# Graph convolutions and a routed expert layer on one core: the late routing spread over four octs, each quad combined over three, the last batch's odd masks on ScalarE, and unread products in TensorE's order

## What was changed

- GpSimd makes no masks for the last batch (batch 7). ScalarE makes its odd ones, each by two instructions, Square of (a-1) and Relu of (1-that); VectorE makes two of its even ones later in its order.
- The gating choice and ranks of batch 5 leave step 8 for the slots of the experts' phase; there routing now spans four octs (EARLY = 4) and stands at later slots: group 2 is placed in slots 16 to 22 and not 8 to 11, group 3 in slots 25 to 27 and not 16 to 18.
- x1 is written to DRAM (8 x 512 KB) and read back for each quad (16 x 256 KB). Before, ScalarE rebuilt it from the normed rows. The kept means and deviations go.
- The combine of a quad is spread over three octs with two buffers each for yc and uc; ScalarE norms all four tiles of it and VectorE none.
- TensorE gets products of ones that nothing reads: 16 and 12 ahead of step 0, 6 behind each of the four pairs in step 8.
- The first weight copies stand in step 8, and expert numbers are loaded for two octs at once.

```diff
--- before.py
+++ after.py
...
-        yc = xh1[:, 0:QT, :]
-        uc = xh1[:, QT:2 * QT, :]
+        yc = [xh1[:, 0:QT, :], xT[:, 0:QT * H].rearrange("p (t d) -> p t d", d=H)]
+        uc = [xh1[:, QT:2 * QT, :], xb[:, 0:QT, :]]
...
-        EARLY = 3
+        EARLY = 4
...
-                wait(sp, pool_mask, b * PAIRS + p - 1 - FIRST)
+                wait(sp, pool_mask, min(b * PAIRS + p - 1, (NB - 1) * PAIRS) - FIRST)
+                if b == NB - 1:
+                    wait(sp, act_mask, p - 1)
...
+            def keep_x1(b):
+
+                sp.wait_ge(dve_h, pair_no(1, b + 1, PAIRS - 1) + 1)
+                sp.dma_start(x1_d[:, b * T:(b + 1) * T, :], x1b[:]).then_inc(x1_kept, 16)
+
+            def x1_load(c):
+
+                wait(sp, dve_out, c - 1)
+                if c < 2:
+                    sp.wait_ge(x1_kept, 16 * NB)
+                sp.dma_start(uc[c % 2], x1_d[:, c * QT:(c + 1) * QT, :]).then_inc(x1_in[c % 2], 16)
...
+                if b > 2:
+                    keep_x1(b - 3)
...
+            keep_x1(NB - 3)
...
-            sp.wait_ge(pool_mask, NB * PAIRS - FIRST)
+            sp.wait_ge(act_mask, PAIRS)
+            keep_x1(NB - 2)
...
-            keep(NB - 2)
...
-                    out_store(o - C0, u)
+                    out_store(o - C0 - 2, u)
+                    x1_load(o - C0)
...
             arrived(0)
-            for q in range(3):
+            for q in range(2):
                 xs_load(q, 0, q % 2)
+            keep(NB - 2)
+            xs_load(2, 0, 0)
             keep(NB - 1)
+            keep_x1(NB - 1)
...
-                for p in range(FIRST if b == 0 else 0, PAIRS):
-                    mask_odd(b, p, b % 2)
-                    if b == NB - 1:
-                        scatter(0, range(6 + p, 7 + p))
-            scatter(0, range(6 + PAIRS, KSEL * T))
+                if b < NB - 1:
+                    for p in range(FIRST if b == 0 else 0, PAIRS):
+                        mask_odd(b, p, b % 2)
+            scatter(0, range(6, KSEL * T))
             for b in range(1, NB):
                 scatter(b, range(KSEL * T))
...
+            def keep_busy(count, bank):
+
+                for n in range(count):
+                    nc.tensor.matmul(TR[:, bank, :].rearrange("p (k d) -> p k d", d=P), onesb[:],
+                                     onesb[:].unsqueeze(1).broadcast_to([P, QT, P]), start=True, stop=True)
...
+                    elif b < NB - 1:
+                        pe.wait_ge(pool_mask, b * PAIRS + p + 1 - FIRST)
                     else:
-                        pe.wait_ge(pool_mask, b * PAIRS + p + 1 - FIRST)
+                        pe.wait_ge(act_mask, p + 1)
...
+                    if not conv1:
+                        if p == 2:
+                            pe.wait_ge(dve_zlo, NB * 4)
+                        keep_busy(6, 1 if p < 2 else 0)
...
+            keep_busy(16, 1)
...
+            keep_busy(12, 1)
...
             def routing(s):
 
-                if s == 3:
+                if s == 4:
+                    ranks(NB - 3, NPLACED)
+                if s == 6:
+                    pe.wait_ge(act_yT, NB * 2 - 2)
+                    gate(NB - 2)
+                if s == 7:
                     pe.wait_ge(act_xh2, (NB - 1) * T + QT)
                     transposes(xn2, 0, 2, pe_yT)
-                if s == 5:
+                if s == 10:
                     pe.wait_ge(act_xh2, NB * T)
                     pe.wait_ge(act_yT, NB * 2 - 1)
                     transposes(xn2, 1, 2, pe_yT)
+                if s == 13:
                     ranks(NB - 2, NPLACED)
-                if s == 8 and NG == NPLACED + 2:
+                if s == 15:
                     counts(NPLACED)
-                if s == 9:
-                    wait(pe, dve_cnt, NG - 1)
+                if s == 17:
+                    pe.wait_ge(dve_cnt, NG - 1)
                     gate(NB - 1)
-                if s == 13:
+                if s == 22:
                     ranks(NB - 1, NG - 1)
-                if s == 15:
+                if s == 24:
                     counts(NG - 1)
 
...
+                    before[:] = experts_before(o * OCT)
+                ex = before[o % 2 * OCT:]
                 for r in range(OCT):
...
+            def mask_square(b, p, parity):
+
+                act.wait_ge(adj_in[p % 2], b * 32 + (p // 2 + 1) * 16)
+                act.wait_ge(pe_ag, pair_no(1, b - 1, p) + 1)
+                nc.scalar.activation(mask[parity][:, 2 * p + 1, :, :], adj_st[:, p % 2, :, P:2 * P], ACT.Square,
+                                     bias=neg1[:, 0:1]).then_inc(act_sq, 1)
+
+            def mask_relu(p, parity):
+
+                act.wait_ge(act_sq, p + 1)
+                m = mask[parity][:, 2 * p + 1, :, :]
+                nc.scalar.activation(m, m.bitcast(f32), ACT.Relu, scale=-1.0, bias=one[:, 0:1]).then_inc(act_mask, 1)
 
...
+                    if at == NB - 1 and p == 0:
+                        mask_square(i, 3, i % 2)
+                        mask_relu(3, i % 2)
...
+                    if p == 2 and not conv1:
+                        act.wait_ge(pack_in, 16 * (2 + FH))
+                        nc.scalar.activation(pack[:, :, B1C:B1C + FH], b1c[:], ACT.Copy).then_inc(act_pack, 1)
...
+                    if at == NB - 2 and p > 0:
+                        mask_square(i + 1, p - 1, 1 - i % 2)
+                        mask_relu(p - 1, 1 - i % 2)
...
-            def combine(c):
-
-                wait(act, dve_out, c)
-                for t in range(QT):
-                    nc.scalar.activation(uc[:, t, :], xhat2[:, bass.ds(c * QT + t, 1), :].rearrange("p o d -> p (o d)"),
-                                         ACT.Identity, scale=std2[:, bass.ds(c * QT + t, 1)],
-                                         bias=mean2[:, bass.ds(c * QT + t, 1)]).then_inc(act_x1c, 1)
...
+            GATED = {0: (0,), 1: (1,), 2: (2, 3), 3: (4, 5), 4: (6, 7)}
+            NORMED = {5: (0,), 6: (1,), 7: (2, 3)}
...
-                    if quad is not None and r == 0:
-                        gated(*quad)
-                    if quad is not None and r == 3:
-                        combine(quad[0])
-                    if quad is not None and r == 6:
-                        combine_norm(quad[0])
+                    if o >= C0 and r in GATED:
+                        gated(o - C0, GATED[r])
+                    if o > C0 and r == 1:
+                        combine_rstd(o - C0 - 1)
+                    if o > C0 and r in NORMED:
+                        combine_norm(o - C0 - 1, NORMED[r])
...
+            def first_copies():
+
+                dve.wait_ge(dve_tiles, 1)
+                ex = experts_of(0, EPAD + AHEAD)
+                dve.wait_ge(act_pack, 1)
+                for r in range(AHEAD):
+                    copy_weights(r, r, ex[EPAD + r])
...
-                if conv1 and conv2:
+                if conv1 and conv2 and at < NB - 1:
                     make_mask(i, PAIRS - 1, parity)
...
-                if at > 2:
+                if 2 < at < NB:
                     choose(i - 3)
...
+                    if not conv1:
+                        first_copies()
                     elu2(i, PAIRS - 1)
                     stats2(i, PAIRS - 1)
+                if at == NB - 2:
+                    make_mask(i + 1, 2, 1 - parity)
...
             def routing(s):
 
-                if s == 2:
-                    choose_values(NB - 2)
-                if s == 3:
-                    choose_indices(NB - 2)
-                if s == 4:
-                    choose_onehot(NB - 2)
-                if s == 6:
-                    take_ranks(NB - 2)
-                if NG == NPLACED + 2:
-                    if s == 8:
-                        place_counts(NPLACED)
-                    if s in range(9, 9 + GROUPS[NPLACED]):
-                        place(B0[NPLACED] + s - 9)
-                    if s == 9 + GROUPS[NPLACED]:
-                        place_tiles(NPLACED)
-                if s == 10:
-                    choose_values(NB - 1)
-                if s == 11:
-                    choose_indices(NB - 1)
-                if s == 12:
-                    choose_onehot(NB - 1)
-                if s == 14:
-                    take_ranks(NB - 1)
+                for n, b in enumerate((NB - 3, NB - 2, NB - 1)):
+                    if s == 9 * n:
+                        choose_values(b)
+                    if s == 9 * n + 1:
+                        choose_indices(b)
+                    if s == 9 * n + 2:
+                        choose_onehot(b)
+                    if s == 9 * n + 5:
+                        take_ranks(b)
                 if s == 16:
+                    place_counts(NPLACED)
+                if s == 17:
+                    place(B0[NPLACED])
+                if s == 21:
+                    place(B0[NPLACED] + 1)
+                if s == 22:
+                    place_tiles(NPLACED)
+                if s == 25:
```

(141 more changed lines are left out.)

121 lines of the change are left out of this document (46 added, 75 removed).

## What the kernel has to compute

```python
# x: (8, 1024, 128) f32, adj: (8, 1024, 1024) int32 of 0/1
def conv(x, w_rel, w_root, b):                 # masks[1] = adj == 1; masks[0] is empty here
    out = einsum('bnd,de->bne', x, w_root) + b
    for r in range(2):
        agg = einsum('bij,bid->bjd', masks[r], x) / deg[r]
        out = out + einsum('bjd,de->bje', agg, w_rel[r])
    return out
h = elu(conv(layernorm(x), w_rel1, w_root1, b1)); h = elu(conv(h, w_rel2, w_root2, b2))
x1 = x + h
z = layernorm(x1)                              # expert layer, E = 16, F = 256, top 2
topk_vals, topk_idx = top_k(z @ gate_w + gate_b, 2); w = softmax(topk_vals)
moe = sum_k w[k] * (relu(z @ w1[e_k] + b1[e_k]) @ w2[e_k] + b2[e_k])
out = x1 + layernorm(z + moe) * gamma + beta
```

## Baseline

| What | Value |
|---|---|
| time, median of 3 (lowest, highest) | 586.14 us (584.68, 588.22) |
| profiled execution: time, span | 586.87 us, 585.1 us |
| busy: TensorE, VectorE, ScalarE, GpSimd | 468.1, 442.6, 344.9, 377.3 us |
| 270 to 280 us: granted TensorE clock | 0.50 |
| 290 to 300 us: TensorE busy, clock | 3.22 us, 0.69 |
| 350 to 370 us: TensorE, ScalarE busy, TensorE instructions | 20.00, 14.98 us, x182 |
| 450 to 470 us: TensorE, VectorE, ScalarE, GpSimd busy, TensorE instructions | 18.10, 17.81, 19.93, 15.59 us, x144 |
| 560 to 572 us: TensorE, GpSimd busy | 0.00, 8.83 us |

### Profiler output for the unedited kernel

How to read it: one execution, slowest core, us unless ns; L and a number is a source line. 1 busy time by engine, 2 the same in 40 slices (tenths; PEclk the granted TensorE clock), 3 DMA queues, 4 the chain that set the end, 5 groups by cost and what they waited for, 6 DMA issues and landing times.

```text
span 585.1 us, 13201 instructions
## 1 busy us (share of the span) xinstructions
PE 468.1 (80%) x3793; PEld 447.1 (76%) x3793; DVE 442.6 (76%) x1818; ACT 344.9 (59%) x990; POOL 377.3 (64%) x358
## 2 busy tenths in 40 slices
PE   2668989999999978998849589999998999898000
PEld 2658989999998977887848589999987888887000
DVE  4575796999998998978757664555698988899564
ACT  3132445464536324444445267777899999999543
POOL 2465554554645465777777777777777777477770
PEclk9798999999999987997959899999999999999555
DMA  8898786868686784118736256666666666664321
GB/s 197 255 321 271 268 268 236 266 240 266 217 272 214 249 283 154 60 71 264 251 103 179 89 160 183 176 196 178 180 174 186 167 182 170 171 183 122 104 66 42
DMA packets 124117, 111.66 MB, mean 191 GB/s; under 512 B 8048, under 2 KB 110736, under 8 KB 123920
## 3 DMA queue, kind: packets, MB, share of 16 engines
q1 hardware_dynamic: 114112, 93.34, 51.2%
q0 software_dynamic: 8192, 16.79, 10.1%
q10 hardware_dynamic: 1744, 0.69, 0.9%
HBM read 65.18 MB, written 37.75 MB: 176 GB/s over the span
## 4 chain that ended last, share of the span: by engine, by line
PE 30%; DVE 24%; ACT 20%; DMA 10%; issue 9%; POOL 4%; SPq 1%; DVEq 1%; POOLq 0%; ACTq 0%
PE AG L676 8%; DMA adj_st<-in_adj 8%; PE AG L508 8%; ACT hid L908 7%; PE AG L693 5%; POOL gath L451 4%; ACT gath L881 4%; DVE vv L1039 4%; DVE st L982 3%; PE TR L662 2%; ACT xn L755 2%; DVE sm L1030 2%; ACT xsT L873 2%; DVE topi L1098 2%; PE AG L510 2%
## 5 line engine op out<-in xcount | busy, mean ns | idle before, releaser
L451 POOL DMA_INDIRECT gath<-expert_outputs,pos x128 | 132.1, 1032 | 44.3 <-issue 44.0
L441 POOL DMA_INDIRECT expert_inputs<-xhat,pos x128 | 126.2, 986 | 41.1 <-issue 37.9
L676 PE MATMUL AG<-pack,hid 128*128 x768 | 123.5, 284 | 13.1 <-DVE ysb L1322 6.6
L676 PEld LDWEIGHTS AG<-pack,hid 128*128 128x128 f32 x768 | 102.1, 193 | 22.0 <-issue 21.8
L508 PE MATMUL AG<-zp,mask_even 128*128 128x258 f32 (+1 forms) x512 | 80.8, 302 | 14.3 <-DVE vv L1039 8.9
L508 PE MATMUL AG<-zp,mask_odd 128*128 128x258 f32 (+1 forms) x512 | 81.1, 303 | 6.6 <-DVE vv L1039 5.2
L508 PEld LDWEIGHTS AG<-zp,mask_even 128*128 128x128 f32 x512 | 68.9, 200 | 16.5 <-issue 15.1
L1322 DVE TENSOR_TENSOR ysb<-AG,pack 128x128 f32<-128x128 f32 x192 | 54.5, 284 | 34.8 <-PE AG L676 34.2
L793 ACT ACTIVATE ee<-vv,neg 128x256 f32<-128x256 f32 x64 | 32.6, 509 | 80.7 <-DVE vv L1039 79.8
L908 ACT ACTIVATE hid<-AG,wc 128x128 f32<-128x128 f32 x216 | 66.6, 370 | 20.0 <-PE AG L693 19.7
L508 PEld LDWEIGHTS AG<-zp,mask_odd 128*128 128x128 f32 x512 | 69.2, 200 | 8.6 <-issue 5.8
(11 more groups left out here) (147 smaller groups left out, 967.8 us busy)
## 6 DMA issues: line engine op xcount, KB each, us to landing
adj_st<-in_adj SPq DMA_DIRECT2D x32, 1024.0 KB, 6.5
expert_inputs<-zero SPq DMA_DIRECT2D x48, 256.0 KB, 8.1
xs<-expert_inputs SPq DMA_DIRECT2D x48, 256.0 KB
expert_outputs<-ysb SPq DMA_DIRECT2D x48, 256.0 KB
xhat<-in_x SPq DMA_DIRECT2D x8, 512.0 KB, 8.1
xhat<-xn SPq DMA_DIRECT2D x8, 512.0 KB, 3.4
out<-h SPq DMA_DIRECT2D x16, 256.0 KB, 2.3
xb<-xhat SPq DMA_DIRECT2D x7, 512.0 KB, 3.5
```

What stands on the lines that cost most here:

```text
L441: pool.indirect_dma_start(xs_d[g][:, :], bass.IndirectOffsetOnAxis(ap=pos[:, b, k, t:t + 1], axis=0), xhat2[:, b * T + t, :], None).then_i ...
L451: pool.indirect_dma_start(gath[c % 4][:, t * KSEL + k, :], None, y_d[g][:, :], bass.IndirectOffsetOnAxis(ap=pos[:, n // T, k, n % T:n % T ...
L676: m = nc.tensor.matmul(YB[r % 2][:, 0:H], hid[:, r % 4, half, :], pack[:, bass.ds(e, 1), W2C + half * H:W2C + (half + 1) * H] .rearrange(" ...
```

## Forecast, written ahead of the run

GpSimd's nearly unbroken indirect DMAs were taken to set the end: oct 19's store near 493 us as gathers reach group 2, the last 48 gathers (63.3 us) ending near 556, plus a 15 us tail: span 571, time 572 us, range 561 to 583.

## Measured

Slower: a run takes 1.4% more time than it did.

The changed kernel takes 594.71 us (median of 5, 592.8 to 600.2) against 586.14 us: ratio 1.0143, 95% interval [1.0107, 1.0179], slower by 1.4%. The profiled execution took 600.2 us, with a span of 598.3 us; it is the longest of the five, 5.5 us above the median, so the trace shows more of a loss (13.2 us between the two spans) than the medians do (8.6 us). The ratios in this document leave out executions over 1.5% above the fastest of the same kernel; the forms with the unread products spread widely (by 7 to 21 us), so up to four of ten of their executions are left out, their ratios lean low, and their medians stand beside the ratios.

The account below looks back on a forecast made before the run.

Parts of the forecast that it names:

- The unread products counted as nothing: TensorE's products that nothing reads: said to lie in waits for DMA, with nothing counted for them.
- 21 us of masks and waits come off GpSimd, and some 9 us reach its first gather: GpSimd before its first gather: four masks and waits go, 21 us; first gather near 386 us instead of 395.2.
- I had foreseen this wait: GpSimd, ready for batch 5 near 315 us, waits some 10 us; slot 17 comes at about 325 us.
- The phase starts 10 us earlier, as step 8 loses one gating: Start of the experts' phase: near 292 us instead of 301.7, since step 8 loses one gating.
- A combining oct takes 9.4 us instead of 10.2: Combining octs, bound by ScalarE: rebuilding x1 (1.5 us) goes, two norms (0.8 us) come, so 9.4 us each.
- the twelve octs ahead of them longer than before: Experts' phase before the combining octs: four denser early octs, then eight at 8.1 us each.
- The strongest way to the other side: Placing at slot 17 slips past 345 us, ScalarE's masks delay steps 6 and 7; gathers 4 us later, 590 us; slower 0.08.

## Afterwards

### Why the prediction was wrong

The prediction was 572 us, faster by 14 us; measured were 594.7 us, slower by 8.6 us. Its sum had four parts: the experts' phase begins at 292 us, takes 201 us to the last store of its 20th oct (oct 19), GpSimd's gathers of group 2 begin at once, and they and the tail take 78.3 us. In the profiled execution these were 316.5, 200.7, 3.1 and 78.1 us. So nearly all of the miss is the first part: the phase began 24.5 us later than forecast.

**The main cause: a wait moved into a step, and products that nothing reads.** The change moves ScalarE's wait for the experts' weights from behind step 8, the last convolution step, into it, among the exponentials, together with VectorE's first weight copies; and it puts the store of batch 6's x1, which waits for VectorE, ahead of the weight loads. So ScalarE stood until the weights landed, 6.4 us in the changed kernel's trace and 9.3 us in that of the form without the unread products. ScalarE's and VectorE's work on the last two pairs of the convolution, the placing of group 1 and the first expert product stood with it; the weights' landing is on the chain that ended last (12.34 us), and is not on it before the change. With this wait and these copies put back behind the step, the form without the unread products went from 590.96 to 583.29 us, that is by 7.7 us (ratio 1.0071 to 0.9929), and the changed kernel itself from 594.71 to 591.17 us (ratio to the kernel before 1.0143 to 1.005). The 52 unread products are the other half. Their removal alone gave 590.96 us, and with the wait out of the way they cost 591.17 - 583.29 = 7.9 us. Both out together give 583.29 us, 11.4 us below the changed kernel and 3.5 us below the kernel before by the medians (ratio 0.9929): all of the loss and a little gain. The Trainium skill says in "Perfetto Trace Analysis", section "Per-instruction lifecycle", that ScalarE, VectorE and GpSimd are strict first-in, first-out; the trace agrees, as the exponential with its input at 300.8 us ran at 305.51 us, right behind the copy that had waited.

**The unread products counted as nothing, since they lie in waits for DMA.** This step failed. In the kernel before, the 28 early ones alone, with nothing else of the change, took it from 586.76 to 590.15 us (ratio 1.0036 [1.0006, 1.0066]). In the changed kernel's trace the 24 in step 8 are through at 304.5 us, ahead of the weights' landing at 305.4 us; with the wait for the weights put back behind the step, three groups of six of them stand on the chain, 1.29 us each.

How the early 28 cost their 3.4 us is not shown. Where they stood they changed nothing: the granted clock from 20 to 40 us is 0.83 in the kernel before with and without them. In the trace of the changed kernel the clock from 80 to 100 and 160 to 180 us is 0.91 and 0.94 (1.2 GHz for part of the stretch, against 2.4 GHz throughout before), and in that of the kernel before with only the early 28 it is 0.91 in both. But a form without any products (weights' wait and masks as in the kernel before) has 0.91 in both as well, and while the first stretch has 0.91 in all five traces with the early products and in one of the five without, the second has anything from 0.91 to 1.00 with them. The clock averaged over whole executions is 0.919 in twelve with the early 28 and 0.923 in 24 without, while the forms of the changed kernel without products lie at 0.918 to 0.925. Nor can the 8.9 us by which step 6 closed later in the changed kernel's trace (246.9 against 238.0 us) be put down to them: in the five traces with the early products it closed between 240.2 and 251.0 us, in the five without between 234.3 and 241.2 us, and in three forms that do the same work up to there it closed at 240.2, 246.9 and 249.5 us. "TensorE: Matmul & The Clock Gate" of the Trainium skill says in its Part 1 that the default is the throttled clock and that activity releases it. The trace of the kernel before agrees: the first eight mask products of step 0, behind a wait of 5.4 us, take 2.06 us, those at 31.5 us take 1.20 us. The forms with the products also spread more widely (7 to 21 us between their fastest and slowest executions, 4 to 8 us without), which suggests that the cost hangs on how the waits of the steps happen to fall; that is only argued.

**21 us of masks and waits come off GpSimd, and some 9 us reach its first gather.** The 21 us were right, the path was not. GpSimd reached batch 5's scatters and then stood 18.4 us for positions that VectorE computes in slot 17 of the experts' phase. I had foreseen this wait and taken 10 us for it, with a phase that begins at 292 us. It began at 316.5 us (at 302.9 us even without the products and with the wait moved back), so that nothing of the 21 us was left: the first gather came at 412.3 us, not at 386 us. Before the change GpSimd ran almost without pauses, but its inputs were not 21 us ahead of it. Batch 5's positions, the last store of the first group's results and GpSimd's first scatter of batch 5, before:

```profile
319.13 0.17 DVE L1173 TENSOR_TENSOR pos<-sel_e,rank 128x16 int32<-128x16 f32 x1
```

```profile
387.48 0.36 SPq L350 DMA_DIRECT2D expert_outputs<-ysb  x1
```

```profile
334.11 0.96 POOL L441 DMA_INDIRECT expert_inputs<-xhat,pos  x1 [0.30 <-issue]
```

The positions were 15 us ahead, the store went out 7.7 us before the first gather at 395.18 us, and at group 2 GpSimd waited 5.6 us for results. With the masks of batch 7 put back on GpSimd, the form without products and with the wait moved back went from 583.29 to 585.76 us. So the 21 us are worth something like 2.5 us there; the intervals of the two ratios, 0.9929 [0.9902, 0.9956] and 0.9971 [0.9945, 0.9996], overlap, so that even this difference is not clear of noise.

**The phase starts 10 us earlier, as step 8 loses one gating.** This step failed by the largest amount: of the 24.5 us, 13.1 us lie between the gating of step 7 and the first expert product (24.4 us by the forecast, 34.1 us before, 37.5 us measured), 8.9 us ahead of the end of step 6 and 2.4 us in step 7. Only some 2 us of the gating's choice stood on the chain before:

```profile
279.57 0.72 DVE top L1092 x8
...
280.43 1.26 DVE topi L1098 x9
```

With it gone, and without products and moved wait, the stretch from step 7's gating to the first expert product fell from 34.1 to 32.0 us. That is 2 us, and step 7 had grown by 2.4 to 3.0 us with ScalarE's masks in its order (29.6 us before, 32.0 to 32.5 us with them, 30.6 us with the masks back on GpSimd). The move of the weights' wait into step 8 was not in the sum at all.

**A combining oct takes 9.4 us instead of 10.2.** Right: eight took 76.3 us (9.54 us each) instead of 82.1 us (10.26 us). The sum also had the twelve octs ahead of them longer than before, and that was right too: 292 to 493 us less eight at 9.4 us leaves 125.8 us, and they took 124.3 us instead of 118.1 us. So the phase as a whole was forecast, and found, no shorter than before. The first four octs, with three batches of routing instead of two, took 57.5 us instead of 53.6 us; the other eight took 8.36 us each instead of 8.07 us (I had taken 8.1). VectorE's stop for the expert numbers, now loaded for two octs at once, is not where these 0.3 us come from: it is 1.5 to 1.6 us in every other oct (first fence) against 1.0 to 1.2 us in every oct before (second fence).

```profile
389.41 0.29 DVE L1259 COPY wc<-pack 128x258 f32 x1 [1.56 <-issue]
```

```profile
378.39 0.29 DVE L1315 COPY wc<-pack 128x258 f32 x1 [1.13 <-ACT hid L908]
```

**The strongest way to the other side** was to be placing behind 345 us with masks that hold up the steps, for 590 us. Its first half came true almost to the microsecond (batch 5's scatters went out at 344.99 us), but for another reason: slot 17 came 28.5 us behind the start of the phase, where I had taken 33 us, and the phase was late.

**Left open:** by what mechanism the early 28 products cost their 3.4 us; how the cost of all 52 divides between them and the 24 of step 8, which no run takes out alone; where the 0.3 us in each of octs 4 to 11 come from.

### What to carry to other kernels

An engine without pauses in the trace is not the only bound if its inputs are ready only a little ahead of it (here 15 us for batch 5's positions and less for the results, where 21 us came off); before its saving is counted, work out when the engines upstream would have them ready. A wait for a large load belongs behind the last instruction that does not need it: placed among the work of ScalarE, which runs in order, it held all that stood behind it, and moving it cost 7.7 us without the unread products and 3.5 us with them. Products that only keep the clock up have to be measured over the whole kernel and over many executions: 28 of them ahead of step 0, in waits for DMA, cost 3.4 us. And a single trace of each form is not enough for a cause in the early steps, when the same work closes step 6 at 240 us in one execution and at 247 us in another.

### What the runs showed of the hardware that I had not expected

- 28 unread products ahead of step 0, added to the kernel before, lengthened it from 586.76 to 590.15 us. The profiled execution had a granted clock of 0.91 from 80 to 100 us and from 160 to 180 us, where the kernel before has 1.00; a form without any such products had 0.91 in both stretches too.
- Ten executions of one form with the products (the changed kernel without the store of batch 6's x1) spread over 580.45 to 595.75 us; the kernel before spread over 584.17 to 590.99 us in 24 executions.
- A 512 KB store of x1 in each step, with its wait, cost nothing that can be measured (586.81 us against 586.96 us), although the DMA engines were busy 0.76 to 0.88 of the time in the three stretches of 40 us from 80 to 200 us.
